# Embedding selects, gathers and Grams of a recommendation tower: another order of Grams, gathers and first loads

**Profile.** One profiled execution on the slowest core, in us unless ns is written; L12 is line 12 of the kernel. 1 busy time (PEld: TensorE's weight loads), 2 busy tenths in 40 slices (PEclk: granted clock), 3 DMA queues, 4 the chain that ended last, 5 costly groups with the idle time before them and its releaser, 6 DMA issues.

```text
span 470.0 us, 14989 instructions
## 1 busy us (share of the span) xinstructions
PE 397.3 (85%) x6516; PEld 224.4 (48%) x6516; DVE 230.4 (49%) x717; ACT 166.9 (36%) x264; POOL 267.1 (57%) x662
## 2 busy tenths in 40 slices
PE   0777789669589999979889999989789999639998
PEld 0444344445445555545445555455346555415476
DVE  2999999406149884034049884034049880000000
ACT  4256756320154443220254443220254443301222
POOL 7888888606338996237238897337238897310000
PEclk9999999959789999999889999999889999959999
DMA  7745722100067722001067721000067101140620
GB/s 275 277 122 157 263 61 44 41 4 15 17 114 146 216 54 43 13 13 22 14 116 150 215 51 44 15 14 18 16 123 164 24 19 22 31 78 4 116 62 0
DMA packets 38235, 37.50 MB, mean 80 GB/s; under 512 B 13781, under 2 KB 26903, under 8 KB 38042
## 3 DMA queue, kind: packets, MB, share of 16 engines
q1 hardware_dynamic: 31594, 29.04, 24.5%
q0 software_dynamic: 6144, 6.30, 6.6%
q10 hardware_dynamic: 432, 1.21, 0.7%
HBM read 28.45 MB, written 8.09 MB: 78 GB/s over the span
## 4 chain that ended last, share of the span: by engine, by line
PE 46%; POOL 19%; DVE 13%; DMA 10%; issue 7%; ACT 4%; ACTq 0%; POOLq 0%; DVEq 0%
PE sel_ps L491 20%; POOL rows L273 12%; DVE onehot L446 9%; DMA rows<-in_tbl_dram,gat_ids 9%; PE tower_ps L536 8%; PE gram_ps L520 8%; POOL spare L269 6%; PE tower_ps L546 6%; ACT vecs L314 3%; DVE tabs L434 2%; PE tower_ps L554 2%; DVE work L429 2%; PE gat_ps L505 2%; DMA work<-in_packed_dram 1%; ACT work L331 1%
## 5 line engine op out<-in xcount | busy, mean ns | idle before, releaser
L273 POOL DMA_INDIRECT rows<-in_tbl_dram,gat_ids x192 | 193.4, 1007 | 131.9 <-DMA rows<-in_tbl_dram,gat_ids 68.3
L491 PE MATMUL sel_ps<-onehot,tabs 128*64 128x512 bf16 x2064 | 237.5, 388 | 35.6 <-ACT vecs L314 18.3
L446 DVE TENSOR_SCALAR onehot<-ids_wide,row_ids 128x512 bf16<-128x512 f16 x688 | 201.7, 364 | 108.7 <-PE sel_ps L491 108.0
L491 PEld LDWEIGHTS sel_ps<-onehot,tabs 128*64 128x64 bf16 x2064 | 125.9, 112 | 141.5 <-issue 36.3
L314 ACT COPY vecs<-sel_ps 64x256 f32<-64x256 f32 x160 | 96.8, 605 | 103.9 <-PE sel_ps L491 94.9
L269 POOL MEMSET spare<- 128x1 f32 x462 | 73.4, 159 | 17.7
L520 PE MATMUL gram_ps<-vecs 64*32 64x32 f32 x4096 | 48.6, 205 | 19.3 <-issue 9.4
L520 PEld LDWEIGHTS gram_ps<-vecs 64*32 64x32 f32 x4096 | 42.0, 109 | 43.1 <-issue 31.1
L536 PE MATMUL tower_ps<-work,w_sb 128*128 128x512 f32 (+1 forms) x160 | 61.2, 528 | 0.0
L453 DVE COPY work<-gram_ps 128x512 f32<-128x512 f32 x8 | 5.2, 687 | 89.0 <-PE gram_ps L520 89.0
L536 PEld LDWEIGHTS tower_ps<-work,w_sb 128*128 128x128 f32 x160 | 29.5, 193 | 19.2 <-issue 17.2
(11 more groups left out here) (13 smaller groups left out, 28.6 us busy)
## 6 DMA issues: line engine op xcount, KB each, us to landing
ids_wide<-ids_scratch SPq DMA_DIRECT2D x40, 256.0 KB, 6.1
rows<-in_tbl_dram,gat_ids POOLq DMA_INDIRECT x192, 2.5
products<-work SPq DMA_DIRECT2D x12, 248.0 KB
products<-work SPq DMA_DIRECT2D x24, 120.0 KB
work<-in_packed_dram SPq DMA_DIRECT2D x5, 512.0 KB, 7.2
work<-products SPq DMA_DIRECT2D x9, 256.0 KB
work<-in_packed_dram SPq DMA_DIRECT2D x3, 640.0 KB, 3.9
work<-in_packed_dram ACTq DMA_DIRECT2D x2, 512.0 KB, 5.7
```

What stands on the lines that cost most here:

```text
L273: nc.gpsimd.indirect_dma_start(out=rows[:, r, k, h, :], out_offset=None, in_=tables[GATHERED[k]], in_offset=bass.IndirectOffsetOnAxis(ap=g ...
L446: last = nc.vector.tensor_scalar(onehot[:, n % RING, c - c0, :], ids_wide[:, k, :], row_ids[chunks[k]][:, c:c + 1], None, ALU.is_equal)
L491: last[at] = nc.tensor.matmul(sel_ps[DIM * at:DIM * at + DIM, n % 2, :], tabs[:, first_chunk[k] + c, part, :], onehot[:, piece_no(u, g, ha ...
```

**Starting point.**

| | before |
|---|---|
| median of 3 runs | 474.49 us |
| the profiled execution | 471.74 us |
| its span | 470.0 us |
| TensorE (PE) busy | 397.3 us, 85% |
| GpSimd (POOL) busy | 267.1 us, 57% |
| VectorE (DVE) busy | 230.4 us, 49% |
| ScalarE (ACT) busy | 166.9 us, 36% |
| mean granted TensorE clock | 0.949 |

**Reference program.**

```python
def reference(dense_ctx, ids, tbl_0, ..., tbl_31, W_top1, b_top1, W_top2, b_top2, W_top3):
    e = jnp.stack([tbl_0[ids[:, 0]], ..., tbl_31[ids[:, 31]]], axis=1)   # (2048, 32, 64), f32
    gram = jnp.einsum('bnd,bmd->bnm', e, e)
    rows, cols = jnp.triu_indices(32, k=1)
    z = gram[:, rows, cols]                                              # (2048, 496)
    h = jnp.concatenate([z, dense_ctx], axis=1)                          # dense_ctx (2048, 16)
    h = jnp.maximum(h @ W_top1 + b_top1, 0.0)                            # 512 wide
    h = jnp.maximum(h @ W_top2 + b_top2, 0.0)                            # 256 wide
    return h @ W_top3                                                    # (2048, 1)
```

**Modification.** The lists of gathers that wait for their own landing, and the gates, are replaced for units 1 to 3. On the loading queue the first two loads of broadcast ids go ahead of the tables of pairs 3 and 4, whose loads stood earlier, and the store of a result goes behind the next unit's loads of Gram products. VectorE makes the first pair's one-hots before it finishes the second pair's pieces. On TensorE the selects of the next unit's first two pairs, the turns of round 1, the Grams and the second and third tower layers take another order; ScalarE's copies follow it. Nothing of the computation is added or left out.

```diff
--- before.py
+++ after.py
@@ -42,10 +42,10 @@
 
 SPACERS = 3
 
-ALONE = [[], [*range(0, 2), *range(9, 11), *range(40, 48)], [*range(6, 11), *range(40, 48)],
-         [*range(6, 11), *range(40, 48)]]
-
-GATES = [{}, {2: 0, 11: 2}, {0: 0, 11: 2}, {0: 0, 11: 2}]
+ALONE = [[], [*range(0, 5), *range(12, 16), *range(46, 48)], [*range(0, 5), *range(11, 15), *range(44, 48)],
+         [*range(0, 3), *range(9, 14)]]
+
+GATES = [{}, {5: 0, 16: 2}, {5: 0, 15: 2}, {3: 0, 14: 2}]
 
 
 def sel_no(u, g):
@@ -211,14 +211,16 @@
 
             first = ROUNDS * 2 * N_GAT
             sp.dma_start(gat_ids[:, 0:first], ids_gat[:, 0:first]).then_inc(gat_ids_in[0], 16)
-            load_stage(2)
             sp.wait_ge(sel_f16_ready, 1)
             sp.dma_start(ids_scratch.rearrange("u k x -> (u k x)").rearrange("(p x) -> p x", p=P), sel_f16[:])\
               .then_inc(scratch_out, 16)
+            sp.wait_ge(scratch_out, 16)
+            load_wide(0, 0)
+            load_stage(2)
+            load_wide(0, 1)
+            load_stage(3)
             sp.dma_start(gat_ids[:, first:], ids_gat[:, first:]).then_inc(gat_ids_in[1], 16)
-            load_stage(3)
-            sp.wait_ge(scratch_out, 16)
-            for w in range(N_SEL // WIDE):
+            for w in range(2, N_SEL // WIDE):
                 load_wide(0, w)
             for g in range(STAGE_SLOTS, N_PAIRS):
                 load_stage(g)
@@ -230,12 +232,12 @@
             for u in range(LAST):
                 for w in range(N_PAIRS):
                     load_wide(u + 1, w)
-                if u > 0:
-                    store(u - 1)
                 sp.wait_ge(gram_emptied, 2 * emptied_no(u + 1, 0, 0))
                 for s in range(Q):
                     rows_out(u, s, slice(0, P), slice(P * s, P * s + P))
                 rows_back(u)
+                if u > 0:
+                    store(u - 1)
             for r in range(ROUNDS):
                 if r == 0:
                     sp.wait_ge(gram_emptied, 2 * emptied_no(LAST, 1, 0))
@@ -337,9 +339,9 @@
                 nc.scalar.activation(h1[:, j, 0:width], tower_ps[:, (v + j) % 2, 0:width], ACT.Relu,
                                      bias=b1_sb[:, j:j + 1]).then_inc(h1_ready, 1)
 
-            def layer2(v):
+            def layer2(v, outs=range(J2)):
                 width = PASSES[v][2]
-                for o in range(J2):
+                for o in outs:
                     act.wait_ge(h2_full, J2 * v + o + 1)
                     nc.scalar.activation(h2[:, o, 0:width], tower_ps[:, (v + o) % 2, 0:width], ACT.Relu,
                                          bias=b2_sb[:, o:o + 1]).then_inc(h2_ready, 1)
@@ -357,8 +359,8 @@
                               packed[:, pair_chunks[g][0]:pair_chunks[g][0] + pair_chunks[g][1], :])\
                    .then_inc(stage_in[g], 16)
             high(0)
+            middle(0)
             high(1)
-            middle(0)
             high(2)
             middle(1)
             high(3)
@@ -371,6 +373,8 @@
             for u in range(UNITS):
                 for g in range(2, N_PAIRS):
                     selected(u, g)
+                    if g == 2 and u > 1:
+                        layer3(u - 2)
                     if u == 0 and g + 4 < N_PAIRS:
                         high(g + 4)
                         middle(g + 4)
@@ -389,25 +393,27 @@
                         layer1(u - 1, 3)
                     else:
                         layer1(u - 1, 1)
+                if u == 0:
+                    gathered(u, 1, 0)
+                    gathered(u, 1, 1)
                 gram(u, 0, 1, (0, 1))
-                for x in range(N_TURNS):
+                for x in range(2 if u == 0 else 0, N_TURNS):
                     gathered(u, 1, x)
-                if 0 < u < LAST:
-                    layer2(u - 1)
                 if u == LAST:
                     layer1(u - 1, 2)
                 gram(u, 1, 0, (0, 1) if u < LAST else (0,))
-                if 0 < u < LAST:
-                    layer3(u - 1)
                 if u == LAST:
                     layer1(u - 1, 3)
-                if u < LAST:
+                    gram(u, 1, 1, (0,))
+                else:
+                    if u > 0:
+                        layer2(u - 1, (0,))
 
                     act.wait_ge(gram_full, emptied_no(u, 1, 1) + 1)
                     selected(u + 1, 0)
+                    if u > 0:
+                        layer2(u - 1, (1,))
                     selected(u + 1, 1)
-                else:
-                    gram(u, 1, 1, (0,))
             layer2(LAST - 1)
             layer3(LAST - 1)
             for v in (LAST, LAST + 1):
@@ -455,8 +461,12 @@
 
             rest(0)
             low(0)
+            one_hots(0, 0, 0)
             rest(1)
-            for g in range(N_PAIRS):
+            one_hots(0, 0, 1)
+            low(1)
+            rest(2)
+            for g in range(1, N_PAIRS):
                 one_hots(0, g, 0)
                 if g + 1 < N_PAIRS:
                     low(g + 1)
@@ -474,14 +484,14 @@
 
         @block.tensor
         def _(pe):
-            def select(u, g):
+            def select(u, g, parts=(0, 1)):
                 n = sel_no(u, g)
-                if n >= 2:
+                if n >= 2 and parts[0] == 0:
                     pe.wait_ge(sel_emptied, n - 1)
                 if u == 0:
                     pe.wait_ge(tabs_ready, g + 1)
                 last = [None, None]
-                for half in range(2):
+                for half in parts:
                     pe.wait_ge(onehot_ready, piece_no(u, g, half, 1) + 1)
                     c0, c1 = halves[2 * g][half]
                     for c in range(c0, c1):
@@ -561,36 +571,48 @@
             for u in range(UNITS):
                 for g in range(2, N_PAIRS):
                     select(u, g)
+                    if g == 2 and u > 1:
+                        layer3(u - 2)
                     if g >= N_PAIRS - N_TURNS:
                         turn(u, 0, g - N_PAIRS + N_TURNS)
-                if u == 1:
+                if u == 0:
+
+                    select(1, 0)
+                    gram(0, 0, 0)
+                    gram(0, 0, 1)
+                    turn(0, 1, 0)
+                    turn(0, 1, 1)
+                    gram(0, 0, 2)
+                    gram(0, 0, 3)
+                    turn(0, 1, 2)
+                    select(1, 1, (0,))
+                    gram(0, 1, 0)
+                    gram(0, 1, 1)
+                    select(1, 1, (1,))
+                    gram(0, 1, 2)
+                    gram(0, 1, 3)
                     pe.wait_ge(w_in, 16 * 5)
-                for c in range(CHUNKS):
-                    if 0 < u < LAST:
+                elif u < LAST:
+                    for c in range(CHUNKS):
                         layer1(u - 1, c)
-                    if u == LAST:
+                        gram(u, 0, c)
+                    turn(u, 1, 0)
+                    turn(u, 1, 1)
+                    select(u + 1, 0)
+                    turn(u, 1, 2)
+                    select(u + 1, 1)
+                    gram(u, 1, 0)
+                    gram(u, 1, 1)
+                    layer2(u - 1, 0)
+                    gram(u, 1, 2)
+                    gram(u, 1, 3)
+                    layer2(u - 1, 1)
+                else:
+                    for c in range(CHUNKS):
                         layer1(u - 1, c // 2, (c % 2,))
-                    gram(u, 0, c)
-                turn(u, 1, 0)
-                turn(u, 1, 1)
-                if u < LAST:
-                    select(u + 1, 0)
-                turn(u, 1, 2)
-                if u < LAST:
-                    select(u + 1, 1)
-                for x in range(3, N_TURNS):
-                    turn(u, 1, x)
-                if u < LAST:
-                    if u > 0:
-                        layer2(u - 1, 0)
-                    gram(u, 1, 0)
-                    if u > 0:
-                        layer2(u - 1, 1)
-                    gram(u, 1, 1)
-                    gram(u, 1, 2)
-                    if u > 0:
-                        layer3(u - 1)
-                    gram(u, 1, 3)
+                        gram(u, 0, c)
+                    for x in range(N_TURNS):
+                        turn(u, 1, x)
             for c in range(CHUNKS):
                 layer1(LAST - 1, 2 + c // 2, (c % 2,))
                 gram(LAST, 1, c)
```

**Outcome.** Change in run time: -5.6%.

The changed kernel takes 446.87 us (median of 4 runs, 444.85 to 448.30) against 472.49 us (median of 4 runs) of the kernel before: a ratio of 0.9442, 95% interval 0.9350 to 0.9534. The profiled execution took 447.69 us, 24 us less than that of before, with a span of 445.7 us. The time forecast was 449.5 us, in a range of 441 to 460.

What follows compares the result with a forecast made beforehand. TensorE was taken to bound the kernel after the first tables are built. Gains of 11 + 4.5 + 5 + 4 + 3 + 1.5 = 29 us, of which 25 were kept, gave 449.5 us, 8 in 10 between 441 and 460.

Steps and rivals of the forecast that it cites:

- waits for gathered rows: TensorE near each unit's end: new lists close these waits, gaining 11 us in the last unit, 4.5 in the two before.
- waits of selects for ScalarE: Between units TensorE waits 2.4 us for the select bank's copy; tower work before two of three waits gains 5 us.
- waits for emptied Gram banks: Gram phases: TensorE waits 5.2 us in all; selects and second-layer pieces placed there gain 4 us.
- waits for one-hots: Selects: VectorE runs close behind TensorE and turns part of the gain into these waits; 25 of 29 us kept.
- Unit 0: Unit 0's Grams: selects between them fill copies and should hold the clock up, 3 us by estimate.
- The start: Kernel start: first one-hots about 1.5 us sooner, handed on by VectorE, busy without a break; gain 1.5 us.
- The strongest way to no gain: Grams, all units: closer gathers hold up instructions, 9.4 us of gaps grow, gathers land late; about 473 us.

**Why the prediction was right, and where it was not.**

The forecast of 449.5 us missed the measured 446.87 us by 2.6 us. It took 25 us off 474.5; measured were 25.6 us off the 472.5 of the kernel before. That this is so close is partly luck. TensorE's terms, from the traces of the kernel before and of the changed one: waits for gathered rows -15.8 us (15.5 forecast), waits of selects for ScalarE -4.9 (5), waits for emptied Gram banks -4.8 (4), the wait in unit 0 for ScalarE's copy of a turn's result -2.7, and TensorE's busy time 392.6 instead of 397.3 us for the same 6516 matmuls, -4.7, at a mean clock of 0.973 instead of 0.949; for these last two only 3 us stood in the sum. On the other side gaps without a releaser cost 7.9 us, for which nothing was put down, another wait for a turn's copy 0.8, and waits for one-hots 0.3, for which 4 were. Together that is 23.9 of the 24.3 us by which the span fell: gains of 32.9 us against 29 forecast, losses of 9.0 against 4, two errors that nearly cancel.

**The main cause is the lists of lone gathers and gates.** A lone gather waits for its own rows to land, a spaced one only for three small memsets. The forecast was that TensorE would no longer wait for gathered rows, 11 us in the last unit and 4.5 in the two before. With the new lists put into the old kernel and nothing else, it took 456.5 us instead of 472.3, 15.8 us less, and no wait of TensorE for rows was left. In the last unit the kernel before sent 29 gathers at 1.66 us each behind its gate and then 8 that wait for their own landing, 3.0 us each, and these ended 11.3 us after TensorE was ready. In the changed kernel the 34 behind the gate run from 332.78 to 386.98 us, (386.98 - 332.78)/33 = 1.64 us from one to the next, and the last one is out some 10 us ahead of the turn that reads it. The slow clock behind the long wait went too: the four large matmuls behind that turn took 3.62 us before and take 1.88 now.

**The waits for ScalarE went as forecast.** 5 us at the borders of units and 4 us for emptied Gram banks were expected. The waits of selects for ScalarE's copies fell from 18.3 to 10.9 + 2.5 us (the 2.5 have no releaser in the profile, but ScalarE makes just that copy then), 4.9 us less, and those for emptied Gram banks from 5.2 to 0.4 us.

**Unit 0 was right in kind, and about right in size.** Selects between its Grams were to fill ScalarE's copies and hold the clock up, for 3 us by estimate; two waits for emptied Gram banks there, 1.23 and 1.17 us, were forecast with the 4 us above, which makes 5.4. With only unit 0's order put back the kernel took 453.0 us instead of 446.9, 6.1 us more, 4.4 of them between the marks of unit 0. Part of it is the 2.7 and 2.6 us of waits that come back; part is likely TensorE's clock, granted at 0.77 from 92 to 145 us with that order and 0.84 with the new, though the kernel before had 0.81 there and one other kernel with the new order 0.81 too. As the clock has two levels, 1.2 and 2.4 GHz, that is 53 x 2 x 0.23 = 24 us at the lower one against 53 x 2 x 0.16 = 17 us.

**The start failed.** First one-hots 1.5 us sooner were to be handed on by a VectorE that is busy without a break. They came sooner, at 11.51 us instead of 12.23, but the engine had been busy without a break already: what counts for such an engine is its idle time, not which piece comes first. It began 0.8 us earlier and then stood 1.15 us for the ids' load, in which it had done a subtraction before, so nothing was left to hand on. Five kernels with the new start begin unit 0's first turn at 71.3 to 72.2 us, three with the old one at 71.0 to 71.1: a loss of 0.2 to 1.2 us up to there for a forecast gain of 1.5. The whole time can't tell: with the start alone put back the kernel took 446.0 us on another chip, 0.9 us less by the time and 4 more by the ratio to the kernel before.

**The strongest way to no gain came true in part, and with another cause.** It said that closer gathers would hold up the supply of instructions and that gaps without a releaser would grow in front of the Grams. They grew from 9.4 to 17.3 us, but the gathers aren't shown to matter: with none of unit 1's gathers beside unit 0's Grams the gaps there were 8.9 us, against 10.1 in the changed kernel and 7.5 and 9.2 in two others with the same gathers and order there (the changed kernel with the old start, and with the second tower layer in smaller pieces). The step that was left out of the sum is the order. In the second Grams of units 1 and 2 the gaps are 0.4 us in the kernel before, 0.6 with the new lists alone, 5.1 with the new orders alone and 5.0 in the changed kernel, so 4.6 of the 7.9 us come from there. Where two chunks of Grams follow each other, TensorE runs through its instructions faster than they come: each gap ends 1.2 to 1.6 us after a transfer of instructions has landed. In unit 2 the gaps of the changed kernel are 1.52 and 2.30 us, the clock falls behind them, and eight large matmuls of the tower take 5.40 us instead of 3.70. With the same large matmuls spread in fours behind each chunk, that phase took 15.4 us instead of 20.8, and the kernel 442.0 us where one with the blocks of eight took 446.0 on the same chip. This is the larger part of why unit 2 of the changed kernel is only 2.1 us shorter than before, and unit 1, with 0.44 and 0.75 us of gaps and a full clock, 8.3. Why the same order has smaller gaps in unit 1 isn't shown.

**The parts may not add up.** The lists alone bring 15.8 us and the orders alone 3.5 by the medians, 6.2 by the ratio, and the whole 25.6; the intervals just allow a plain sum. With the old lists the reordered Grams made TensorE wait 19.9 us for rows instead of 15.8. What was taken off for VectorE, 4 us, had the wrong reason: the waits for one-hots stayed at 17.5 us (17.2 before), and what ate into the gain were the gaps in the supply.

**What to carry to other kernels.**

Cost a change to a helper engine's pacing by two numbers from the trace, the step of one item in each mode and the time at which the consumer is ready: 34 x 1.66 = 56 us against the 61 us from the gate's opening (347.26) to the turn (407.99) was enough to place this one. Do it together with the traffic that will then run beside it, since the same lone gather took 2.7 us in a quiet phase and 4.7 among other transfers. And where thousands of small matmuls are issued, place large ones between them evenly, not in blocks behind twice as many. Where two kernels ran on different chips, compare each with what ran beside it, and look at the stretch of the trace that the edit touches.

**What the runs showed of the hardware.**

The gaps fall at fixed places in TensorE's stream: in the second Grams of unit 1 behind 149 and 141 small matmuls, in those of unit 2 behind 188 and 180, in each of four kernels with this order. (Matmuls are counted here as the trace has them: 128 in a chunk of Grams, so 512 in a round and not 1024, and 4096 in the kernel.) In the changed kernel's unit 0 (timeline of TensorE):

```profile
96.47 1.08 PE L530 MATMUL gram_ps<-vecs 64*32 64x32 f32 x104 [1.90 <-issue]
97.48 1.09 PE L515 MATMUL gat_ps<-ident,rows 128*128 128x128 f32 x8
99.01 0.29 PE L530 MATMUL gram_ps<-vecs 64*32 64x32 f32 x15 [0.43 <-ACT work L333]
100.13 1.50 PE L530 MATMUL gram_ps<-vecs 64*32 64x32 f32 x128 [0.83 <-issue]
104.14 1.42 PE L530 MATMUL gram_ps<-vecs 64*32 64x32 f32 x113 [2.50 <-issue]
```

Between the first gap and the second lie 104 + 8 + 15 = 127 matmuls, between the second and the third 128, each with its weight load, so about 256 instructions, whatever they are. The block that took 1.50 us to run was followed by the next one 104.14 - 100.13 = 4.0 us after its start.

That the gaps are waits for instructions can be read from the trace. It has 51 transfers of 16 KiB each on a queue for instructions (packets, MB, share):

```profile
q8 instruction: 51, 0.84, 0.7%
```

In the changed kernel one of them lands at 95.16, one at 98.81 and one at 102.72 us, and the three gaps above end at 96.47, 100.13 and 104.14 us, 1.3 to 1.4 us later. So it is with all 105 gaps in front of Grams in the eight traces: each ends 1.2 to 1.6 us after such a landing. From 90 to 126 us a transfer took 1.02 us on average in the changed kernel and 1.05 us without gathers beside it, so the gathers didn't slow them there.

The section "Instruction fetch mechanics" of "Runtime: NRT & Kernel Launch" in the Trainium skill says that an engine's instructions are refilled in blocks of 256; the trace agrees with that size. It also says that the cost of crossing a block's boundary is mostly hidden; among the Grams of this kernel it is not, with up to 2.5 us at one boundary. With four large matmuls behind each chunk the gaps were 0.36 us at most in these phases of units 1 and 2, at a clock of 1.00.

The clock fell in unit 2 although TensorE never stood still for longer than 2.30 us there: granted 0.87 from 302.6 to 329.2 us with the gaps, with TensorE busy for 22.60 of 26.60 us, and 1.00 in the phase with the small pieces, busy for 19.89 of 21.30 us. A gap alone doesn't settle it: behind 1.32 us the eight large matmuls took 5.40 us in the kernel with the old start, behind 1.34 us they took 3.70 in the one with the old lists.
